# Whole rows of h stored and loaded, and a partition's two edge rows of a step side by side in DRAM

## The diff under test

The edges' tables (`xs_d`, `hs_d`, `a0_d`, `a1_d`, `x1s_d`, `x1d_d`, `q_d`) are laid out so that the two rows of a partition in a step are neighbours in DRAM (1 KB, for `q_d` 2 KB, in a piece); `ye_d` and `xyg_d` keep the old layout. The row numbers follow: `row_i` by its iota, and a new table `rq` of `q_d`'s rows beside `rr`. `hs_d` is stored and loaded with all 128 partitions, row 0 of a tile with them; so the carry, which overwrites that row, waits until the store has read it, and the segment sums, the carries, the means and their stores of the first edge stage run two iterations later.

```diff
     def by_step(a):
+        return a[0:C, :].rearrange("(q p j) f -> q p j f", j=J, p=128)
+
+    def by_tile_pair(a):
         return a[0:C, :].rearrange("(q j p) f -> q p j f", j=J, p=128)
...
-                    pool.iota(row_i[:, :], pattern=[[128, T]], base=0, channel_multiplier=1).then_inc(made.sem, 1)
+                    pool.iota(row_i[:, :].rearrange("p (q j) -> p q j", j=J), pattern=[[W, NS], [1, J]], base=0,
+                              channel_multiplier=J).then_inc(made.sem, 1)
...
+                    dve.tensor_scalar(at_p[:, :], rr[:, :], 127, None, ALU.bitwise_and)
+                    dve.tensor_scalar(at_j[:, :], rr[:, :], 7, 1, ALU.logical_shift_right, ALU.bitwise_and) \
+                        .then_inc(setup_c.sem, 1)
+                    done()
+                    dve.tensor_scalar(at_j[:, :], at_j[:, :], -127, None, ALU.mult)
+                    dve.tensor_tensor(rq[:, :], rr[:, :], at_p[:, :], ALU.add).then_inc(setup_c.sem, 1)
+                    done()
+                    dve.tensor_tensor(rq[:, :], rq[:, :], at_j[:, :], ALU.add)
...
-        def carry(act, s, b, j, width, sums):
+        def carry(act, s, b, j, width, sums, kept=None):
...
+            if kept:
+                act.wait_ge(kept.sem(nb), kept.at(s + 1 if nj == 0 else s, nb))
             act.activation(M[0:1, nb, nj, 0:width], sums[0:1, j, 0:width], ACT.Copy).then_inc(carried.sem, 1)
...
-            dve.memset(L[0:1, :, 1], 0.0)
...
-                for s, b in steps_at(k, r, 6, NS):
+                for s, b in steps_at(k, r, 8, NS):
                     sums_ready(dve, s)
...
-                for s, b in steps_at(k, r, 4, NS):
+                for s, b in steps_at(k, r, 6, NS):
                     build_same(dve, s, b)
...
-                for s, b in steps_at(k, r, 2, NS):
+                for s, b in steps_at(k, r, 4, NS):
                     load_keys(sp, s, b)
...
-                    sp.dma_start(hs_v[s][1:128], M[1:128, b, :, 0:F]).then_inc(stored3.sem(b), 16)
-                for s, b in steps_at(k, r, 7, NS):
+                    sp.dma_start(hs_v[s], M[:, b, :, 0:F]).then_inc(stored3.sem(b), 16)
+                for s, b in steps_at(k, r, 9, NS):
...
-                for s, b in steps_at(k, r, 5, NS):
-                    carry(act, s, b, 0, F + 1, halves(SS[b % 2]))
+                for s, b in steps_at(k, r, 7, NS):
+                    carry(act, s, b, 0, F + 1, halves(SS[b % 2]), stored3)
...
-                for s, b in steps_at(k, r, 5, NS):
+                for s, b in steps_at(k, r, 7, NS):
                     sum_segment(pe, s, b, 0, F + 1, halves(SS[b % 2]))
...
-        run_phase(7, {"vector": l0a_dve, "gpsimd": l0a_pool, "sync": l0a_sp, "scalar": l0a_act, "tensor": l0a_pe,
+        run_phase(9, {"vector": l0a_dve, "gpsimd": l0a_pool, "sync": l0a_sp, "scalar": l0a_act, "tensor": l0a_pe,
...
-                    sp.dma_start(L1[1:128, b], hs_v[s][1:128]).then_inc(fetched.sem(b), 16)
+                    sp.dma_start(L1[:, b], hs_v[s]).then_inc(fetched.sem(b), 16)
...
-                    gather(pool, q_d, rr, s, b, GQ)
+                    gather(pool, q_d, rq, s, b, GQ)
```

More of the change, by code:

```diff
@@ L194, in gnn_kernel @@
         rr = sb("rr", [128, T], i32)
+        rq = sb("rq", [128, T], i32)
         row_i = sb("row_i", [128, T], i32)
@@ L247, in gnn_kernel @@
             tmp2 = sb("tmp2", [128, T], fp32, ph)
+            at_p = sb("at_p", [128, T], i32, ph)
+            at_j = sb("at_j", [128, T], i32, ph)
             trash_i = sb("trash_i", [128, GT], i32, ph)
@@ L398, in _ @@
                     done()
-                    dve.tensor_scalar(rr[:, :], tmp[:, :], float(FAR), float(C - 1), ALU.add, ALU.min)
+                    dve.tensor_scalar(rr[:, :], tmp[:, :], float(FAR), float(C - 1), ALU.add, ALU.min) \
+                        .then_inc(setup_c.sem, 1)
+                    done()
+                    dve.tensor_scalar(at_p[:, :], rr[:, :], 127, None, ALU.bitwise_and)
+                    dve.tensor_scalar(at_j[:, :], rr[:, :], 7, 1, ALU.logical_shift_right, ALU.bitwise_and) \
+                        .then_inc(setup_c.sem, 1)
+                    done()
+                    dve.tensor_scalar(at_j[:, :], at_j[:, :], -127, None, ALU.mult)
+                    dve.tensor_tensor(rq[:, :], rr[:, :], at_p[:, :], ALU.add).then_inc(setup_c.sem, 1)
+                    done()
+                    dve.tensor_tensor(rq[:, :], rq[:, :], at_j[:, :], ALU.add)
                     dve.wait_ge(loaded.sem, 16 * len(loads))
@@ L817, in gnn_kernel @@
         gathered.open(J), stored.open(1), stored3.open(1), stored2.open(1), marked.open(J), sum_sb.open(3)
-        xs_v, hs_v, a0_v, a1_v, x1s_v, x1d_v, q_v, ye_v = (by_step(a) for a in (
-            xs_d, hs_d, a0_d, a1_d, x1s_d, x1d_d, q_d, ye_d))
+        xs_v, hs_v, a0_v, a1_v, x1s_v, x1d_v, q_v = (by_step(a) for a in (xs_d, hs_d, a0_d, a1_d, x1s_d, x1d_d, q_d))
+        ye_v = by_tile_pair(ye_d)
         def l0a_dve(dve):
             dve.memset(M[:, :, :, F:F + 1], 1.0)
-            dve.memset(L[0:1, :, 1], 0.0)
             def first(k, r):
-                for s, b in steps_at(k, r, 6, NS):
+                for s, b in steps_at(k, r, 8, NS):
                     sums_ready(dve, s)
@@ L903, in second @@
             def second(k, r):
-                for s, b in steps_at(k, r, 5, NS):
-                    carry(act, s, b, 1, F + 1, halves(SS[b % 2]))
+                for s, b in steps_at(k, r, 7, NS):
+                    carry(act, s, b, 1, F + 1, halves(SS[b % 2]), stored3)
             def third(k, r):
@@ L1612, in gnn_kernel @@
         y4 = by_group(xy_d[0:N, F:2 * F], J4)
-        xyg_v, xyg_tiles = by_step(xyg_d), by_tiles(xyg_d)
+        xyg_v, xyg_tiles = by_tile_pair(xyg_d), by_tiles(xyg_d)
         def rows4(s):
```

## What the kernel has to compute

```python
def sage_conv(x, src, dst, W_l, b_l, W_r, num_nodes):
    msg = x[src]
    agg = jax.ops.segment_sum(msg, dst, num_segments=num_nodes)
    cnt = jax.ops.segment_sum(jnp.ones((src.shape[0],), x.dtype), dst, num_segments=num_nodes)
    agg = agg / jnp.maximum(cnt, 1.0)[:, None]
    return agg @ W_l + b_l + x @ W_r
...
h = jnp.maximum(_layernorm(x, axis=-1), 0.0)
x = x + L0(h)   # out = sage(relu(sage(h)))
h = jnp.maximum(_layernorm(x, axis=-1), 0.0)
x = x + L1(h)   # attention over edges: K[src] * Q[dst] * E, exp, segment sums of V * score and of score
h = jnp.maximum(_layernorm(x, axis=-1), 0.0)
x = x + L2(h)   # segment sum, two matmuls, each with a batch norm over all nodes and ReLU
h = jnp.maximum(_layernorm(x, axis=-1), 0.0)
x = x + segment_sum(alpha[:, None] * (h @ W)[src], dst)
```

## Where the time went without the edit

| What | Value |
|---|---|
| time, median of 3 runs | 6105.0 us (6097.63 to 6107.52) |
| profiled execution: its time, its span | 6102.34 us, 6100.6 us |
| busy: PE, DVE, ACT, POOL | 69%, 47%, 50%, 50% of the span |
| DMA packets | 999605, of them 864803 in the class "under 2 KB" |
| DMA queue q1 (plain transfers) | 869377 packets, 723.73 MB, 39.3% of 16 engines' span |
| `hs_d<-M` issues, first and last | 40.6 us, 915.9 us |
| first edge stage, 300 to 750 us: steps | 17 + 18 + 17 = 52 |
| the same, 450 to 600 us: granted clock, DMA share, GB/s | 0.72, 0.47, 122 |
| second edge stage, 1500 to 1650 us: steps, granted clock, DMA share, GB/s | 16, 0.94, 0.44, 119 |

### One profiled run, no edit

One profiled execution on the slowest core, in us unless ns is written; L12 is line 12 of the kernel. 1 busy time (PEld: TensorE's weight loads), 2 busy tenths in 40 slices (PEclk: granted clock), 3 DMA queues, 4 the chain that ended last, 5 costly groups with the idle time before them and its releaser, 6 DMA issues. The chain is left out here.

```text
span 6100.6 us, 108659 instructions
## 1 busy us (share of the span) xinstructions
PE 4235.4 (69%) x21192; PEld 3271.4 (54%) x21192; DVE 2876.7 (47%) x12680; ACT 3052.4 (50%) x7819; POOL 3055.5 (50%) x3081
## 2 busy tenths in 40 slices
PE   4666667878888879999887885333376785635666
PEld 3555556766676669999555553222243354423333
DVE  4445546744444447777566663111173364421222
ACT  3555558965445559999566663000002463323544
POOL 5555547743333336556577776888606415550000
PEclk7677779999999999999677766555599998768999
DMA  4444443334444445555555553333499964436887
GB/s 87 117 118 123 121 119 114 113 97 120 123 123 120 121 142 172 170 169 174 135 141 145 149 149 99 62 62 62 82 277 320 279 174 101 101 48 223 271 271 247
DMA packets 999605, 890.83 MB, mean 146 GB/s; under 512 B 99928, under 2 KB 864803, under 8 KB 999265
## 3 DMA queue, kind: packets, MB, share of 16 engines
q1 hardware_dynamic: 869377, 723.73, 39.3%
q0 software_dynamic: 129888, 163.79, 14.0%
HBM read 543.17 MB, written 349.24 MB: 146 GB/s over the span
## 5 line engine op out<-in xcount | busy, mean ns | idle before, releaser
L537 POOL TENSOR_TENSOR dO<-dX,b 128x256 f32<-128x256 f32 x391 | 285.1, 729 | 1146.8 <-DMA xy_d<-dO 1089.6
L660 PE MATMUL bank<-dT,w1r 128*128 128x256 f32 x1564 | 516.6, 461 | 254.5 <-ACT dhid L619 254.0
L807 ACT ACTIVATE M<-bank 1x129 f32<-1x129 f32 (+2 forms) x591 | 157.8, 267 | 1038.4 <-PE bank L797 978.4
L1525 POOL DMA_INDIRECT xy_d<-AG,acc_x x198 | 309.8, 1565 | 383.9 <-ACT AG L1857 167.3
L660 PEld LDWEIGHTS bank<-dT,w1r 128*128 128x128 f32 x1564 | 311.8, 222 | 351.6 <-issue 304.8
L797 PE MATMUL bank<-M,S 128*128 128x129 f32 (+2 forms) x1188 | 318.0, 358 | 257.5 <-DVE S L785 256.3
L1583 PE MATMUL bank<-YE,P 128*128 128x128 f32 x792 | 189.5, 429 | 441.2 <-DMA YE<-ye_d,rr 441.2
L674 PE MATMUL bank<-w2lr,dhid 128*128 128x128 f32 x3128 | 474.2, 302 | 3.1 <-DVE dO L556 3.1
L674 PEld LDWEIGHTS bank<-w2lr,dhid 128*128 128x128 f32 x3128 | 459.8, 219 | 15.4 <-DVE dO L556 4.6
L769 POOL DMA_INDIRECT G<-a_d,ss_i x396 | 382.0, 965 | 140.7 <-issue 93.8
L797 PEld LDWEIGHTS bank<-M,S 128*128 128x128 f32 x1188 | 259.5, 245 | 348.0 <-issue 246.3
(11 more groups left out here) (209 smaller groups left out, 12330.8 us busy)
## 6 DMA issues: line engine op xcount, KB each, us to landing
xy_d<-dO SPq DMA_DIRECT2D x390, 256.0 KB, 3.6
xyb<-xy_d SPq DMA_DIRECT2D x195, 512.0 KB, 4.2
dX<-in_x_dram SPq DMA_DIRECT2D x390, 128.0 KB
ys<-xy_d SPq DMA_DIRECT2D x195, 256.0 KB
yb<-xy_d SPq DMA_DIRECT2D x195, 256.0 KB, 4.4
out_dram<-x SPq DMA_DIRECT2D x195, 256.0 KB
KQ<-keys_d SPq DMA_DIRECT2D x297, 128.0 KB, 4.2
a_d<-OUT SPq DMA_DIRECT2D x198, 128.0 KB, 6.5
```

Source lines behind the costliest of these rows:

```text
L537: pool.tensor_tensor(dO[0:P, b, :, 0:F], dX[0:P, b, :, :], b2[0:P, :].unsqueeze(1).to_broadcast([P, J, F]), ALU.add) \
L660: last = pe.matmul(bank[1][:, m * W:m * W + J * P], w1r[:, m * 128:(m + 1) * 128], dT[:, b % 2, 0:J * P], start=True, stop=True)
L807: act.activation(M[0:1, nb, nj, 0:width], sums[0:1, j, 0:width], ACT.Copy).then_inc(carried.sem, 1)
L1525: pool.indirect_dma_start(xy_halves, bass.IndirectOffsetOnAxis(ap=index[:, t:t + 1], axis=0), AG[:, b, a, :], None, compute_op=ALU.add).th ...
```

## Timing with the edit

Change in run time: -5.8%.

The kernel after takes 5752.34 us (median of 4 runs, 5748.03 to 5756.26), the kernel before 6103.95 us beside it: a ratio of 0.9425, 95% interval 0.9409 to 0.9441, or 352 us less.

The account below looks back on a forecast made before the run. It took the first edge stage's full SyncE queue and its ScalarE-TensorE chain as the bound: 6105 less 89 us for the queue, plus 7 for drain and small table operations, about 6023 us; 8 times in 10 between 5945 and 6085.

Parts of the forecast that it names:

- an uneven h store: First edge stage: 127 partitions do not spread over the DMA engines; the means' store, stuck 5.35 us in the median, should free.
- The rival: First edge stage: GpSimd's second gather holds the stuck issue, so it stays; 6155 us with the carry's wait; slower 0.12.
- The carry's feared wait for the h store: First edge stage: the carry waits for the h store to land, adding about 0.5 us a step.
- the second edge stage was given nothing: Next edge stage, h only loaded: the means' store issues in 0.41 us; no gain entered the sum.
- a queue without slack: First edge stage: the SyncE queue has no slack, and late loads hold VectorE and, through S, TensorE.
- what the queue adds to the chain: First edge stage, ScalarE and TensorE chain: wait for S, 0.67 us a step, plus some statistics waits; estimate 0.9, 89 us.
- the waits for S and for statistics: First edge stage: TensorE's wait for S, 0.67 us a step, and some statistics waits; together estimated at 0.9 us a step.
- the 3.4 us a step that ScalarE waits for segment sums: First edge stage: segment sums stand behind dense matmuls on TensorE, so the stuck issue's 5 us is not given back.
- the layout: Edge tables: packets twice as long fall in stages that TensorE or GpSimd holds; given nothing.
- the drain: First edge stage: two more steps of lag drained without dense work, estimated to cost 5 us.

## Looking back

### Why the prediction was wrong

**The main cause.** The transfers of h covered 127 partitions, and such a transfer went, by all that these traces show, through a single DMA engine; it held up what SyncE issued right behind it. With nothing changed but each h transfer cut into pieces of 112 and 15 partitions the kernel took 5735.66 us, against 6099.9 us before beside it; with h moved on all 128 partitions and the two iterations of lag, but in the old layout, 5754.26 us; with all of the change 5752.34 us. The number of engines is read from a count of small packets (under 512 B): a transfer of 128 partitions has 15 more than one of 127. The trace does not number the engines, so "one" is inferred.

The Trainium skill, "DMA: Bandwidth & Descriptors", section "Why a DMA increments its semaphore by 16 and not by 1", says that a transfer runs on the largest number of engines up to 16 that divides the slowest dimension of both its sides, for 127 partitions on one, and that each of them posts its own increment. The counts agree: 15 small packets fewer for 127 partitions than for 128, and 30 more for pieces of 112 and 15 than for 127 in one.

**Right: what was stuck and why.** In the first edge stage the store of the means, issued behind the h store, was stuck for 5.35 us in the median. The prediction put this down to an uneven h store and let it go away; the issue takes 0.55 us now. The rival, that GpSimd's second gather held it because both ended at 511.86 us, fell: the gathers still last 1.00 and 0.96 us and that store is not stuck. The carry's feared wait for the h store is in no row of the kernel after; SyncE has slack instead, 154.7 us between 300 and 700 us.

**Wrong: the second edge stage was given nothing.** That is the larger miss, 174.5 us. The step that failed: from an unstuck store there (0.41 us) the prediction took it that a load of 127 partitions does no harm. What was stuck there was another issue, that of the load of the keys (from which VectorE builds S), right behind the h load. Its median of 374 ns is one over three stages, and hid it. One step of the kernel before shows it:

```profile
1702.32 0.27 SPq L1035 DMA_DIRECT2D L<-hs_d  x1
1702.93 5.55 SPq L777 DMA_DIRECT2D KQ<-keys_d  x1
1703.14 0.42 DVE L785 TENSOR_TENSOR S<-KQ,key_p 128x256 f32<-128x256 f32 x1 [5.10 <-DMA KQ<-keys_d]
```

And the waits of that stage before, 1500 to 2100 us, have it near their top:

```profile
DVE S L785 <- DMA KQ<-keys_d: 309.9, 61, 5.8
```

That is 309.9/62 = 5.0 us a step, of which 9.68 - 7.94 = 1.74 us came back. The rest, 3.3 us a step, turned into waits of VectorE for TensorE, which is busy 91% of the stretch read in the kernel after (454.92 of 500 us); its waits there, 1300 to 1800 us:

```profile
DVE dO L568 <- PE bank L702: 140.0, 63, 2.4
DVE M L1012 <- PE bank L1105: 69.8, 63, 1.2
```

With h loaded on 127 partitions in the old layout, all else whole, the stage took 984.3 us again instead of 809.5. The page of before had the sign too: S waited 510.3 us for the keys in the whole run. So had the trace: between 1500 and 2100 us SyncE waited for nothing, just as in the first stage, where the prediction read this rightly as a queue without slack. The second stage was counted among those that TensorE or GpSimd holds, while TensorE was busy 81% of it (485.17 of 600 us).

**Wrong in size: the first edge stage.** Forecast were 0.9 us a step, 89 us; 183.4 us came, 1.85 us a step over the 99 steps and 1.63 in the stretch read (8.65 to 7.02 us). The term that was mis-sized is what the queue adds to the chain in which ScalarE and TensorE wait for each other. Only the waits for S and for statistics were counted, and the 3.4 us a step that ScalarE waits for segment sums were taken as fixed. They fell to 137.9/57 = 2.4 us. TensorE's busy time for the same work fell from 281.84/52 = 5.42 to 225.87/57 = 3.96 us a step, its granted clock rose from 0.73 to 0.91, and of the dense matmul that stands ahead of a segment sum the median fell from 634 to 379 ns, four of them a step:

```profile
L660 PE MATMUL bank<-dT,w1r x208: 379/634/767, 302.0 to 746.6; 128*128 128x256 f32 x104
```

```profile
L678 PE MATMUL bank<-dT,w1r x225: 379/379/792, 299.7 to 695.8; 128*128 128x256 f32 x113
```

By the medians that is four times 0.255 us, 1.0 us a step, about what ScalarE's wait lost. With both h transfers put back on 127 partitions, all else as after, clock and median went back too, to 0.71 and 634 ns; in the four other kernels whose h store covered 128 partitions or was cut in two the clock between 300 and 700 us was 0.85 to 0.91.

No run held the clock and let the queue go, but the steps of the kernel after can be sorted by their clock. Here are four, from one h store to the next (columns as in the stage tables: stretch, its length; busy us of PE, PEld, DVE, ACT, POOL; granted clock, DMA share, GB/s):

```profile
490.89:497.65 6.76, 3.51 (x24) 3.09 (x24) 4.46 (x24) 4.59 (x15) 3.92 (x5) 1.00 0.61 159
497.65:506.11 8.46, 6.11 (x24) 5.31 (x24) 4.11 (x23) 4.59 (x15) 6.53 (x7) 0.60 0.46 132
506.11:514.11 8.00, 5.04 (x24) 4.36 (x24) 4.94 (x27) 4.59 (x15) 4.10 (x6) 0.79 0.42 123
514.11:520.95 6.84, 3.51 (x24) 3.08 (x24) 3.71 (x21) 4.67 (x15) 2.73 (x3) 1.00 0.55 152
```

Of the 58 steps between 304 and 713 us 46 ran at a clock of 0.98 to 1.00 and took 6.8 us in the mean; the other 12, at 0.57 to 0.79, took 8.1 us. In the kernel before, a high clock helped little: its six steps at 0.93 to 1.00 between 300 and 750 us still took 8.04 to 8.34 us, one of them this:

```profile
524.07:532.11 8.04, 5.32 (x37) 4.89 (x35) 4.34 (x24) 5.76 (x18) 4.69 (x5) 0.93 0.44 126
```

So, as an estimate from these steps, freeing the queue at a low clock is worth 8.65 - 8.1, about half a microsecond a step, less than the 0.9 us forecast; the larger part of this stage's gain came with the clock, which rose in it once the queue was free.

**Right: the layout and the drain.** No gain was expected of longer packets, and beside whole rows they gave none (5754.26 us without them, 5752.34 with). By themselves, with 127 rows, they are not idle: they halve the pieces of the h load, and with both h transfers on 127 partitions in the new layout the second stage took 828.8 us instead of 985.4. Of the two iterations of lag 5 us were expected, and the stretch from the last h store to the first h load grew by 6.9 us; no run took the lag alone away, so this is a size that fits, not a cause shown.

### What to carry to other kernels

Look for transfers of 127 partitions: move the row that nobody needs as well, or cut the transfer into pieces (112 and 15 gave the whole gain here). Where an issue takes microseconds, look at the transfer ahead of it, stage by stage, since a median over several stages hides it; and take no comfort from a DMA share of 0.46, a mean over 16 engines. Where SyncE waits for nothing in a stage, its queue may set the pace, whatever the shares of the others say. When a wait is priced, ask also what TensorE's clock did in steps without that wait.

### What the runs showed of the hardware

- A transfer of 127 partitions does not give itself away by its own issue: in the old layout the h store issued in 0.25 us with 127 partitions and 0.38 with 128, in the new one in 0.73 and 0.56. The price falls on the transfer behind it, stuck at issue (the store of the means 5.35 us in the median before, 4.76 with both h transfers put back on 127 partitions) and late in landing: 9.6 us in the median for the keys in the second stage before.
- The price depends on the pieces: a load of 127 KB as 254 pieces of 512 B cost the second stage 175 us, as 127 pieces of 1 KB 18 us. How much of the price of the second is hidden behind TensorE's own work was not tried.
- TensorE's granted clock was 0.73 in the first edge stage with the stuck queue and 0.91 in the same stage without, with the same matmuls a step; a step at a clock of 0.57 to 0.79 took 8.1 us there, one at 0.98 to 1.00 6.8 us.
